# Routed attention: one query buffer with half-row products, maxima in seven slots, the shift two slots early

### What does this kernel compute?

```python
def gqa(x, wq, wk, wv, wo, n_kv):          # 8 heads of 16
    q = (x @ wq).reshape(B, S, 8, 16).transpose(0, 2, 1, 3)
    k = ...                                # repeated to 8 heads
    v = ...
    scores = jnp.einsum('bhqd,bhkd->bhqk', q, k) / jnp.sqrt(16.)
    attn = jax.nn.softmax(scores, axis=-1)
    out = jnp.einsum('bhqk,bhkd->bhqd', attn, v)
    return out.transpose(0, 2, 1, 3).reshape(B, S, 128) @ wo
...
sel = jnp.argmax(jax.nn.softmax(logits, axis=-1), axis=-1)
out = jnp.where((sel == i)[:, None, None], gqa(x, *params[i], nkv), out)
```

### Which lines change?

The two query buffers become one, `q4`, with each head in its own rows and no zeros, so VectorE writes and shifts both heads with one instruction. Scores and maxima multiply only the rows of their head (64 or 50). GpSimd no longer writes the zeros. The 32 later maxima of a stage are spread over seven slots instead of nine, and the first four maxima of the stage after and the shift stand in the second last slot before the stage, where they stood in the last.

```diff
--- before.py
+++ after.py
@@ -194,11 +194,11 @@
     items = [(-1,) + item for item in maxima(0)]
     for stage in range(STAGES2):
         after = maxima(stage + 1) if stage + 1 < STAGES2 else []
-        slot = NT * stage - 1
+        slot = max(NT * stage - 2, -1)
         items += [(slot,) + item for item in after[:AHEAD]]
         items += [(slot, "shift", g, stage % NC) for g in (2 * (stage // NC), 2 * (stage // NC) + 1)]
         later = after[AHEAD:]
-        items += [(NT * stage + k * NT // len(later),) + item for k, item in enumerate(later)]
+        items += [(NT * stage + k * (NT - 2) // len(later),) + item for k, item in enumerate(later)]
     items += [(min(NT * (n + 1) + 2, QUADS + 1), "sum", n, 0) for n in range(STAGES2)]
     items += [(min(NT * (n + 1) + 3, QUADS + 1), "norm", n, 0) for n in range(STAGES2)]
     items += [(min(NT * (NC + c + 1) + 4, QUADS + 1), "out", c, 0) for c in range(NC)]
@@ -391,9 +391,7 @@
         p2 = big[0:T, o:o + 8 * CH].rearrange("p (r j q) -> p r j q", r=4, j=2)
         o = max(o + 8 * CH, 2 * SP + NT * D + 4 * SP)
 
-        q_even, o = place("q_even", o, [T, 4, SP], FR)
-        q_odd = nc.alloc_sbuf_tensor_at("q_odd", [T, 4, SP], FR, offset=nc.lookup_mloc(rings).addr)
-        q_head = (q_even, q_odd)
+        q4, o = place("q4", o, [128, 4, SP], FR)
         head_rows = (slice(0, 64), slice(64, T))
         k4, o = place("k4", o, [128, 4, SP], FR)
         qk_high, o = place("qk_high", o, [128, 2, SP], FR)
@@ -754,13 +752,7 @@
                         nc.gpsimd.memset(mpad[:], 0.0)
                     if t == LOOKS_IN + 3:
                         link(nc.gpsimd.memset(v2[:], 0.0))
-                        nc.gpsimd.memset(v2[:, :, :, K1:K1 + 1], 1.0)
-                    if t == LOOKS_IN + 4:
-                        pool.wait_ge(wnorm_ready, t - 1)
-                        link(nc.gpsimd.memset(q_even[head_rows[1], :, :].bitcast(FP32), 0.0))
-                    if t == LOOKS_IN + 5:
-                        nc.gpsimd.memset(q_odd[head_rows[0], :, :].bitcast(FP32), 0.0).then_inc(pads_zero, 1)
-                        pool.wait_ge(pads_zero, 1)
+                        nc.gpsimd.memset(v2[:, :, :, K1:K1 + 1], 1.0).then_inc(pads_zero, 1)
 
             stream()
             pool.wait_ge(pv_done, ALL_CHUNKS)
@@ -1522,11 +1514,10 @@
                     dve.wait_ge(build_high, i + 1)
                     part = slice(CH * c, CH * (c + 1))
                     sign = q_sign if kind == "q" else k_sign
-                    for dst, rows in zip(q_head, head_rows) if kind == "q" else [(k4, slice(0, T))]:
-                        last = nc.vector.scalar_tensor_tensor(
-                            dst[rows, g, part], qk_high[rows, "qk".index(kind), part].bitcast(FP32), sign[rows, :],
-                            ps[rows, i % BUILD_BANKS * BANK:i % BUILD_BANKS * BANK + CH], ALU.mult, ALU.add)
-                    last.then_inc(build_read, 1)
+                    nc.vector.scalar_tensor_tensor(
+                        (q4 if kind == "q" else k4)[0:T, g, part], qk_high[0:T, "qk".index(kind), part].bitcast(FP32),
+                        sign[0:T, :], ps[0:T, i % BUILD_BANKS * BANK:i % BUILD_BANKS * BANK + CH],
+                        ALU.mult, ALU.add).then_inc(build_read, 1)
                 for r, item in enumerate(RING):
                     ring_step(r, *item[1:])
                     if item[1:] == ("shift", 0, 0):
@@ -1579,10 +1570,8 @@
                         stage_max(g // 2 * NC + t // 3)
                 elif kind == "shift":
                     part = slice(CH * c, CH * (c + 1))
-                    for q, rows in zip(q_head, head_rows):
-                        last = nc.vector.tensor_tensor(q[rows, n, part], bank[rows, 0:CH],
-                                                       q[rows, n, part].bitcast(FP32), ALU.add)
-                    last.then_inc(ring_read, 1)
+                    nc.vector.tensor_tensor(q4[0:T, n, part], bank[0:T, 0:CH], q4[0:T, n, part].bitcast(FP32),
+                                            ALU.add).then_inc(ring_read, 1)
                 elif kind == "sum":
                     over = small[0:T, 20:20 + 3 * 4]
                     nc.vector.reciprocal(over, bank[0:T, 0:3 * 4]).then_inc(ring_read, 1)
@@ -2035,7 +2024,8 @@
                 bank = ps[:, (5 + r % 3) * BANK:(6 + r % 3) * BANK]
                 if kind == "max":
                     g, t, j = n // (2 * NT), n // 2 % NT, n % 2
-                    last = mm(bank[0:T, 0:CH], q_head[j][:, g, T * t:T * (t + 1)], k4[0:T, g, CH * c:CH * (c + 1)])
+                    rows = head_rows[j]
+                    last = mm(bank[0:T, 0:CH], q4[rows, g, T * t:T * (t + 1)], k4[rows, g, CH * c:CH * (c + 1)])
                 elif kind == "shift":
                     pe_.wait_ge(m_ready, n // 2 * NC + c + 1)
                     for i in range(3):
@@ -2076,8 +2066,9 @@
                             for j in range(2):
                                 g = 2 * (gc // NC) + n % 2
                                 at = (2 * (n % 2) + j) * BANK
-                                last = mm(ps[0:kk, at:at + CH], k4[0:T, g, T * kt:T * kt + kk],
-                                          q_head[j][:, g, CH * c:CH * (c + 1)])
+                                rows = head_rows[j]
+                                last = mm(ps[0:kk, at:at + CH], k4[rows, g, T * kt:T * kt + kk],
+                                          q4[rows, g, CH * c:CH * (c + 1)])
                             last.then_inc(s3_ps, 1)
                             for r in thirds[n - 2 * m]:
                                 ring_item(r)
```

### What did one profiled run look like?

One profiled execution on the slowest core, in us unless ns is written; L12 is line 12 of the kernel. 1 busy time (PEld: TensorE's weight loads), 2 busy tenths in 40 slices (PEclk: granted clock), 3 DMA queues, 4 the chain that ended last, 5 costly groups with the idle time before them and its releaser, 6 DMA issues. The chain is left out here.

```text
span 1121.8 us, 17218 instructions; the slowest of 8 cores (1117.0 to 1121.8 us)
## 1 busy us (share of the span) xinstructions
PE 949.5 (85%) x5316; PEld 705.1 (63%) x5316; DVE 826.2 (74%) x3498; ACT 699.0 (62%) x1106; POOL 202.8 (18%) x296
## 2 busy tenths in 40 slices
PE   2689999999989999998989889884666377999986
PEld 1568887878767777776767667652445234555554
DVE  0455555667996889978998998768996578777751
ACT  0278888789978888888878876832223140554453
POOL 0000000002323224223333332332561000000000
PEclk9889999999999999999999998996778577888888
DMA  4332111111121121111111111000000100000000
GB/s 103 87 87 65 39 26 26 26 43 34 37 66 45 45 63 27 26 26 26 27 26 26 27 25 26 1 1 1 1 1 10 19 1 0 1 1 1 1 7 13
DMA packets 40697, 31.23 MB, mean 28 GB/s; under 512 B 16579, under 2 KB 40222, under 8 KB 40606
## 3 DMA queue, kind: packets, MB, share of 16 engines
q1 hardware_dynamic: 39302, 29.02, 11.5%
q10 hardware_dynamic: 1304, 1.11, 0.4%
HBM read 4.36 MB, written 0.52 MB: 4 GB/s over the span
## 5 line engine op out<-in xcount | busy, mean ns | idle before, releaser
L1635 PE MATMUL ps<-pt_whole,v_all 114*128 114x342 f32 x864 | 277.0, 457 | 0.0
L1635 PEld LDWEIGHTS ps<-pt_whole,v_all 114*128 114x128 f32 x864 | 160.8, 193 | 66.7 <-issue 3.3
L1292 DVE CUSTOM_DVE_ANT_0 rings<-rings 114x1025 f32<-114x1025 f32 x144 | 183.0, 1271 | 5.0
L782 ACT ACTIVATE rings<-ps 114x1026 f32<-114x1026 f32 (+1 forms) x146 | 149.8, 1026 | 54.8 <-PE ps L1635 29.0
L782 ACT ACTIVATE pt_whole<-ps 114x1026 f32<-114x1026 f32 x144 | 148.1, 1028 | 49.9 <-PE ps L1883 47.3
L922 ACT ACTIVATE rings<-rings,rowmax 114x1025 f32<-114x1025 f32 x144 | 166.1, 1154 | 18.1 <-DVE rowmax L1292 17.9
L1883 PEld LDWEIGHTS ps<-ident,rings 114*114 114x114 f32 x1296 | 137.2, 135 | 37.2 <-issue 21.7
L1883 PE MATMUL ps<-ident,rings 114*114 114x114 f32 x1296 | 150.2, 261 | 0.0
L1021 ACT ACTIVATE big<-ps 114x684 f32<-114x684 f32 (+1 forms) x108 | 75.5, 739 | 101.4 <-PE ps L1635 100.1
L1289 DVE TENSOR_SCALAR rings<-rings 114x1025 f32<-114x1025 f32 x144 | 102.4, 711 | 43.8 <-ACT rings L782 29.2
L1573 DVE TENSOR_REDUCE stage<-ps 114x1 f32<-114x342 f32 (+1 forms) x216 | 99.0, 507 | 34.3 <-PE ps L1635 34.1
(11 more groups left out here) (272 smaller groups left out, 1517.4 us busy)
## 6 DMA issues: line engine op xcount, KB each, us to landing
q_high<-pair_high SPq DMA_DIRECT2D x96, 85.5 KB, 2.1
q_rest<-pair_rest SPq DMA_DIRECT2D x96, 85.5 KB, 2.2
k_all<-pair_high SPq DMA_DIRECT2D x48, 85.5 KB, 2.1
k_all<-pair_rest SPq DMA_DIRECT2D x48, 85.5 KB, 2.2
base<-in_position_table SPq DMA_DIRECT2D x1, 513.0 KB
w_vo<-in_L_attn_Wv ACTq DMA_DIRECT2D x1, 512.0 KB
w_o<-in_L_attn_Wo ACTq DMA_DIRECT2D x1, 512.0 KB
routes<-in_L_ffn_W_q SPq DMA_DIRECT2D x2, 256.0 KB
```

What stands on the lines that cost most here:

```text
L782: return nc.scalar.activation(dst, src, ACT.Copy)
L1292: nc.vector.tensor_tensor_reduce(out=mring[:, s % 3, 0:SEQ], in0=ring[:, s % 2, 0:SEQ], in1=mring[:, s % 3, 0:SEQ], scale=-1.0 / math.sqrt ...
L1635: return nc.tensor.matmul(out_, lhsT, rhs, start=start, stop=stop)
```

### How fast was the old version?

| | us |
|---|---|
| three runs | 1122.24, 1169.02, 1125.78 (median 1125.78) |
| the profiled execution's own time | 1123.63 |
| its span in the profile, slowest core | 1121.8 |
| TensorE, VectorE, ScalarE, GpSimd busy | 949.5, 826.2, 699.0, 202.8 |
| routed part: builds from 904.7, maxima from 928.8, six stages from 952.3 to about 1107, the output until 1121.8 | |

### Faster or slower?

Slower: a run takes 1.6% more time than it did.

| | before | after |
|---|---|---|
| median of the runs, us | 1124.97 | 1142.96 |
| ratio, with its 95% interval | | 1.0163 (1.0132 to 1.0195) |
| profiled span of the slowest core, us | 1121.8 | 1140.1 |
| TensorE busy, VectorE busy, us | 949.5, 826.2 | 978.3, 813.0 |

The kernel is slower by 1.6%. It was forecast 2.6% faster. One run of the kernel before (1169.02 us), one of the changed kernel (1219.89 us), one with the new order alone (1187.87 us) and two with sixty-six rows were slow, with the cores of a die at a lower granted clock; all ratios, and the time with sixty-six rows, go by the fast runs, while the medians of four runs keep a slow one.

A forecast was written before the change was run, and what follows sets the result against it. No engine was full; a TensorE-VectorE hand-over and a stop at each stage's end set the time. About 25 us from five stages, 3 to 4 from builds and 2 from the last stage, near 30 us, gave 1096 us, between 1078 and 1114.

The forecast's parts named there:

- a hand-over between TensorE and VectorE and a stop at each stage's end: Mixed stages of about 27 us: no engine full; the hand-over and a stop with TensorE idle 1.92 us set the time.
- Two shift additions fewer in each stage: Each stage's shift: two of four additions removed, 2 x 0.52 us; the other two run under slot 8's scores.
- The builds: Building queries and keys: twelve VectorE writes of 0.58 us lost, 7 us, about half taken back, leaving 3 to 4 us.
- The last stage: Final stage, without maxima: gains about 2 us from paired scores.
- Overlap of products in different halves: Stage scores: 18 pairs on separate rows save up to 0.16 us each, 2.9 us, of which perhaps half shows.
- 1 to 2 us more from a clock that stays high: Each stage's end: with the 1.9 us stop gone, TensorE's clock stays high, an estimated 1 to 2 us more.
- the strongest way to the other side: Stages: lighter TensorE work keeps 1.2 GHz, products do not overlap, about 1135 us; slower by over 2% given 0.05.

### Why was the prediction wrong?

The prediction had the kernel 2.6% faster, at 1096 us; it went from 1124.97 to 1142.96 us, 1.6% slower. The main cause is TensorE's clock. Products on 50 or 64 rows in place of 114 hold the granted clock at 0.50 to 0.61 of full in the five mixed stages (those that also compute the maxima of the next), which is 1.2 GHz all or most of the time, and make TensorE, with next to no idle time, what sets the stage's length: 30 to 34 us in place of 27. With nothing but the rows of the products set back to 114, the changed kernel took 1094.6 us, at the full clock from the second mixed stage on and with 22.8 us a stage there. So the half rows cost 48.4 us, and all the rest of the change had gained 29.0 us (1094.6 against 1123.56 of the kernel before in the same series). That kernel multiplies both heads' rows together, so its scores are sums over two heads: it measures the cost and can't be used.

Step by step:

- What bounds the stage before, a hand-over between TensorE and VectorE and a stop at each stage's end: as far as it was tested, right. The new order of the work alone, on the old buffers, took a stage from 27.2 to 23.4 us and the kernel to 1103.15 us (ratio 0.982); with half rows, at a clock of 0.50, it is worth only 6.0 us (1148.95 us in the old order, 1142.96 us in the new one). Of the 3.8 us, 1.4 are the stop, which went from 1.92 to 0.56 us. The rest I put down mostly to the clock, without a run that separates it from the packing: before, the clock was at 1.2 GHz for 3.4 to 6.8 us from each stop between mixed stages, and without the long stop it was full from 959 us to the end of the last stage. The estimate for the clock had been 1 to 2 us.
- Two shift additions fewer in each stage, 1.0 us of VectorE's work: one buffer in place of two, with all rows in the products, brought 0.6 us of it to the stage (23.4 to 22.8 us), about the 0.56 us by which the shift's second addition had still held up a score.
- The builds, 3 to 4 us to gain from twelve writes fewer: from the first build to the first maximum's product they went from 23.0 to 18.3 us, so 4.7 us. The 36 maxima behind them then ran at a clock of 0.53 in place of 0.71 and gave about 3.7 us back (17.0 to 20.7 us until the stage's maxima were together).
- The last stage, 2 us to gain from paired scores: from its first score to its last value it went from 23.1 to 19.3 us. More than the forecast, but mostly by the clock, which was 0.72 before and 0.89 after; with all rows in the products it was 1.00, and the stage took 19.3 us without any pairs. The pairs helped in the first 4.4 us, at 1.2 GHz: a slot took 2.14 us there against 2.71 us before at the same clock.
- Overlap of products in different halves: it happens, with starts 10 ns apart. "Perhaps half" of 2.9 us a stage would show, the prediction said. At the full clock none did: a slot with five maxima took 2.48 us with half rows and 2.49 us with all rows. The likely reason is that VectorE's five reductions, 2.2 us, fill most of it. At 1.2 GHz it was worth 5.3 us a stage, as a kernel with both heads' products on rows 0 to 63 showed (38.7 against 33.4 us).
- The step that failed: "1 to 2 us more from a clock that stays high". It was the sum's assumption for the whole change, and it holds for the order of the work only. The runs showed a granted clock of 0.50 to 0.61 in its place, which cost 48.4 us. The prediction did name lighter work at 1.2 GHz as the strongest way to the other side, at 1135 us and with no overlap between the halves; the clock came so, the missing overlap did not. It gave all times slower by over 2% a chance of 0.05. Its sum let only the stop lower the clock, as in the trace before the low stretches between mixed stages went with a stop.

That the kernel with all rows, at 1094.6 us, comes close to the 1096 us forecast is luck. The forecast had about 9 us in it from overlapping pairs (half of 2.9 us in five stages, and 2 us in the last), which brought nothing at the full clock. In their place came more from the rest than the forecast had counted: 4.4 us a stage (27.2 to 22.8 us) against about 3.5, and 3.8 us in the last stage.

What it is about the half rows was narrowed by three kernels. Both heads on rows 0 to 63, with no products side by side, had a clock of 0.50 in a mixed stage, so overlap isn't the reason. Both on rows 0 to 65 had it too, so keeping to one half of the rows isn't. With half rows in the maxima alone, a mixed stage had 0.64 on the slowest core and up to 0.96 on others, and each took longer from its changes between half and full rows as well. In the changed kernel's last stage, where only the scores have half rows, the clock rose to full after 4.4 us. So few rows in scores and maxima together held the clock down; in the maxima alone they did so part of the time at most, and in the scores alone they weren't tried in a mixed stage. Each product on few rows keeps TensorE as long as one on many (0.32 us at the full clock, 0.63 us at 1.2 GHz behind values, with 64 rows as with 114), but seems to count for less when the clock is granted; this reason is argued and not shown, and where between 66 and 114 rows the change lies wasn't tried.

The Trainium skill, "TensorE: Matmul & The Clock Gate", section "What's actually happening", says that the clock is set by how busy TensorE has been. By the profile's busy time, in which the ends of products are modelled, this case doesn't agree: at 33.0 us busy of 33.4 the clock was 0.50, and at 22.1 of 22.8, with all rows, 1.00. The same page of the Trainium skill, section "Part 3: Packing small matmuls — row/col tiling", has products in different row groups run at the same time, and here the trace agrees, with starts 10 ns apart.

### What carries over to other kernels?

Products on half of the rows take as long as full ones and can lose TensorE half of its clock, even while it is hardly idle: keeping the zeros in the other half can be the faster kernel, and was here (1103.15 us with the zeros and the new order, 1142.96 us without the zeros). Before a change that makes products lighter, look at what bounds the stretch; here overlapping products gained nothing at the full clock (2.48 against 2.49 us a slot), and the clock was there to be lost. When a change has several parts, time them apart: this one's schedule alone was 1.8% faster than before.

### What did the runs show of the hardware?

- In the mixed stages, scores and maxima on 64 rows, on 66 rows or on 64 and 50 rows in turn ran at a granted clock of 0.50 to 0.61 with TensorE busy 97% of the time or more; the same products on 114 rows had 1.00 at 97% busy. In a stage without maxima, scores on 64 and 50 rows had 1.00.
- One kernel can differ in clock from core to core: with half rows in the maxima alone, the same mixed stage had means from 0.64 to 0.96, and the cores' spans went from 1139.0 to 1164.7 us.
- Two products on rows 0 to 63 and 64 to 113 start 10 ns apart and run together. A change between a product on half of the rows and one on all of them cost about 0.27 us at 1.2 GHz (0.55 in place of 0.28 us between starts). The Trainium skill, "TensorEngine Tiling (Array Packing)", section "Key Properties", says that a change of tiling mode drains TensorE; the trace agrees with a cost of that kind.
- In the kernel before, the clock was at 1.2 GHz for 3.4 to 6.8 us from each stop of 1.9 us between mixed stages, and for 13.7 us from the one at the last stage. With the stop down to 0.56 us it was full from 959 us to the end of the last stage.
